# Retention also norms and turns the tokens for the quantised network, in place of a stage between them

## The diff under test

Retention gets, a chunk behind its sum into X, the statistics (VectorE, 9 and 10 steps behind the chunk's first tile), 1/deviation and shift (four small GpSimd operations, 10), the norm (four ScalarE activations, 12), the turn (four TensorE transposes into an O bank that the chunk's outputs have left, 14) and the copy to hT_all (ScalarE, 14). Its list of steps is five longer. The stage `q_front` is no longer called.

```diff
--- before.py
+++ after.py
@@ -838,7 +838,10 @@
         sc.close_block()
 
 
-def retention(core, name, weights):
+def retention(core, name, weights, hT_all):
...
@@ -879,10 +882,15 @@
         s_sum, s_centred, s_square, s_group_var = sc.sem("sum"), sc.sem("centred"), sc.sem("square"), sc.sem("group_var")
         s_group_root, s_group_rstd, s_unit = sc.sem("group_root"), sc.sem("group_rstd"), sc.sem("unit")
         s_own, s_aT, s_gated, s_out, s_done = sc.sem("own"), sc.sem("aT"), sc.sem("gated"), sc.sem("out"), sc.sem("done")
+        stats2, moments2 = sc.sb("stats2", [P, TPC, 6]), sc.sb("moments2", [P, TPC, 2])
+        rstd2, shift2 = sc.sb("rstd2", [P, TPC]), sc.sb("shift2", [P, TPC])
+        Y2 = sc.sb("normed2", [P, TPC, P])
+        s_stats2, s_moments2, s_var2, s_rstd2 = sc.sem("stats2"), sc.sem("moments2"), sc.sem("var2"), sc.sem("rstd2")
+        s_shift2, s_norm2, s_turn2, s_hT2 = sc.sem("shift2"), sc.sem("norm2"), sc.sem("turn2"), sc.sem("hT2")
         block = sc.open_block()
 
         def steps(step):
-            for s in range(-STATS, TILES + 10):
+            for s in range(-STATS, TILES + 15):
                 step(s)
 
         def tile_exists(s):
@@ -916,6 +924,18 @@
                 pool.wait_ge(s_shift, 2 * c + 1)
                 pool.tensor_tensor(shift[:, c % 2], core.const("zero"), shift[:, c % 2], ALU.subtract).then_inc(s_shift, 1)
 
+            def deviation2(c):
+                if c > 0:
+                    pool.wait_ge(s_norm2, TPC * c)
+                pool.wait_ge(s_moments2, c + 1)
+                pool.tensor_tensor(rstd2[:], moments2[:, :, 1], core.const("eps5"), ALU.add).then_inc(s_var2, 1)
+                pool.wait_ge(s_var2, c + 1)
+                pool.tensor_tensor(rstd2[:], rstd2[:], core.const("mhalf"), ALU.pow).then_inc(s_rstd2, 1)
+                pool.wait_ge(s_rstd2, c + 1)
+                pool.tensor_tensor(shift2[:], moments2[:, :, 0], rstd2[:], ALU.mult).then_inc(s_shift2, 1)
+                pool.wait_ge(s_shift2, 2 * c + 1)
+                pool.tensor_tensor(shift2[:], core.const("zero"), shift2[:], ALU.subtract).then_inc(s_shift2, 1)
+
             def sum_keys(c):
                 pool.wait_ge(s_term, 4 * c + 2)
                 pool.tensor_tensor(kT[:, c % 2], terms[:, 0, 0], terms[:, 0, 1], ALU.add).then_inc(s_k, 1)
@@ -944,7 +964,7 @@
                 run(s, (-3, sum_keys), (-2, sum_queries))
                 if tile_exists(s + 2):
                     heads(s + 2)
-                run(s, (6, unit), (7, open_gate), (TPC - STATS, deviation))
+                run(s, (6, unit), (7, open_gate), (TPC - STATS, deviation), (10, deviation2))
 
             steps(step)
 
@@ -973,6 +993,8 @@
                     pe.wait_ge(s_v, c + 1)
                     if c >= 2:
                         pe.wait_ge(s_centred, c - 1)
+                    if c >= 4:
+                        pe.wait_ge(s_hT2, c - 3)
                 for h in range(H):
                     for b in range(BPT):
                         rows = slice(b * S, (b + 1) * S)
@@ -1029,13 +1051,21 @@
                     last = pe.matmul(psum[:, A_BANK, t * P:(t + 1) * P], gated[:, t * P:(t + 1) * P], w("wo"), start=True, stop=True)
                 last.then_inc(s_out, 1)
 
+            def turn_next(c):
+                pe.wait_ge(s_norm2, TPC * c + TPC)
+                if c + 2 < CHUNKS:
+                    pe.wait_ge(s_centred, c + 3)
+                for t in range(TPC):
+                    last = pe.transpose(psum[:, O_BANK + c % 2, t * P:(t + 1) * P], Y2[:, t], ident)
+                last.then_inc(s_turn2, 1)
+
             def step(s):
                 if tile_exists(s):
                     scores(s)
                 run(s, (-4, keys), (-3, queries), (-2, values), (7, turn_outputs))
                 if tile_exists(s - 1):
                     weighted(s - 1)
-                run(s, (-5, turn_normed), (-4, swapped_keys), (-3, swapped_queries), (-2, gates), (8, output))
+                run(s, (-5, turn_normed), (-4, swapped_keys), (-3, swapped_queries), (-2, gates), (8, output), (14, turn_next))
 
             steps(step)
 
@@ -1079,11 +1109,23 @@
                 act.wait_ge(s_own, c + 1)
                 act.activation(aT[:], psum[:, A_BANK], ACT.Identity, bias=w("gn_b"), scale=w("gn_w")).then_inc(s_aT, 1)
 
+            def apply2(c):
+                act.wait_ge(s_shift2, 2 * c + 2)
+                if c > 0:
+                    act.wait_ge(s_turn2, c)
+                for t in range(TPC):
+                    act.activation(Y2[:, t], X[:, c * TPC + t], ACT.Identity, bias=shift2[:, t:t + 1],
+                                   scale=rstd2[:, t:t + 1]).then_inc(s_norm2, 1)
+
+            def next_out(c):
+                act.wait_ge(s_turn2, c + 1)
+                act.activation(hT_all[:, c * CHUNK:(c + 1) * CHUNK], psum[:, O_BANK + c % 2], ACT.Copy).then_inc(s_hT2, 1)
+
             def step(s):
                 run(s, (-2, values_out), (7, outputs))
                 if tile_exists(s + APPLY):
                     apply(s + APPLY)
-                run(s, (-5, normed_out), (-2, gates_out), (4, squares), (5, roots))
+                run(s, (-5, normed_out), (-2, gates_out), (4, squares), (5, roots), (12, apply2), (14, next_out))
 
             steps(step)
 
@@ -1143,6 +1185,20 @@
                 dve.wait_ge(s_out, c + 1)
                 at = X[:, c * TPC:(c + 1) * TPC]
                 dve.tensor_tensor(at, psum[:, A_BANK].rearrange("p (t c) -> p t c", c=P), at, ALU.add).then_inc(s_done, 1)
+
+            def statistics2(c):
+                dve.wait_ge(s_done, c + 1)
+                for t in range(TPC):
+                    last = dve.bn_stats(stats2[:, t], X[:, c * TPC + t])
+                last.then_inc(s_stats2, 1)
+
+            def aggregate2(c):
+                dve.wait_ge(s_stats2, c + 1)
+                if c > 0:
+                    dve.wait_ge(s_shift2, 2 * c)
+                for t in range(TPC):
+                    last = dve.bn_aggr(moments2[:, t], stats2[:, t])
+                last.then_inc(s_moments2, 1)
 
             def step(s):
                 run(s, (9, add))
@@ -1154,7 +1210,7 @@
                 run(s, (4, sums))
                 if tile_exists(s + STATS):
                     statistics(s + STATS)
-                run(s, (4, centre), (-4, lambda c: term(c, 1)), (-3, lambda c: term(c, 3)))
+                run(s, (4, centre), (-4, lambda c: term(c, 1)), (-3, lambda c: term(c, 3)), (9, statistics2), (10, aggregate2))
 
             steps(step)
         sc.close_block()
@@ -3091,7 +3147,6 @@
             cross_attention(core, name, name, hT_all, context, scale, mask)
 
         def quantised():
-            front(core, "q_front", lambda n: None, hT_all)
             quantised_ffn(core, "q_ffn", "q_ffn", hT_all)
 
         def third_self():
@@ -3126,7 +3181,7 @@
-            8: lambda: retention(core, "retention", "retention"),
+            8: lambda: retention(core, "retention", "retention", hT_all),
         }
         for n in SUBLAYERS:
             if n in steps:
```

## The computation

```python
x = x + _L2_attn_ref(_layernorm(x, axis=-1), W_Q, W_K, W_V, W_G, W_O, gn_weight, gn_bias)   # retention
x = x + _L2_ffn_ref(_layernorm(x, axis=-1), w1, b1, w2, b2)                                 # quantised network

def _L2_attn_ref(X, ...):
    Q, K, V = (einsum('bshd,hde->bhse', Xh, W) for W in (W_Q, W_K, W_V))    # 8 heads of 16
    Q, K = _xpos(Q), _xpos(K)                                               # rotation with a scale
    att = einsum('bhsd,bhtd->bhst', Q, K) * D                               # D: causal decay by gamma
    Y = einsum('bhst,bhtd->bshd', att, V)
    Yn = group norm of Y over each head's 16 channels, * gn_weight + gn_bias
    G = X @ W_G
    return G * sigmoid(G) * Yn @ W_O

def quant_act_uint8(x):                       # the first thing that _L2_ffn_ref does with its input
    s = maximum(max(x), EPS) / 255.0          # one maximum over all 4096 tokens
    q = clip(round(x / s), 0.0, 255.0) * s
```

## Baseline

| | |
|---|---|
| time, median of 3 | 4538.0 us (4530.13 to 4539.53) |
| the profiled execution's own time, and its span | 4530.94 us, 4529.1 us |
| TensorE, weight loads | 3535.1 us (78%), 2466.6 us (54%) |
| VectorE, ScalarE, GpSimd | 2810.2 (62%), 2348.1 (52%), 2329.9 us (51%) |
| mean granted TensorE clock | 0.893 |

### One profiled run, no edit

One profiled execution on the slowest core, in us unless ns is written; L12 is line 12 of the kernel. 1 busy time (PEld: TensorE's weight loads), 2 busy tenths in 40 slices (PEclk: granted clock), 3 DMA queues, 4 the chain that ended last, 5 costly groups with the idle time before them and its releaser, 6 DMA issues. The chain is left out here.

```text
span 4529.1 us, 119692 instructions
## 1 busy us (share of the span) xinstructions
PE 3535.1 (78%) x44662; PEld 2466.6 (54%) x44662; DVE 2810.2 (62%) x7222; ACT 2348.1 (52%) x5745; POOL 2329.9 (51%) x2417
## 2 busy tenths in 40 slices
PE   6999869999998289793884999975389997766736
PEld 4666546666665166462662666643156665443424
DVE  6888756666665423574344888845768886744635
ACT  5777635555554044481223777732367775634613
POOL 4555556666664433573334555543145554815633
PEclk9999979999999599895996999986589998977958
DMA  1111110000000122101221111000011111000023
GB/s 59 35 35 35 34 53 10 5 7 10 10 2 2 58 75 67 35 6 53 73 63 39 35 36 38 30 7 7 0 40 35 38 36 48 3 1 6 2 76 88
DMA packets 90229, 145.89 MB, mean 32 GB/s; under 512 B 9984, under 2 KB 66432, under 8 KB 89344
## 3 DMA queue, kind: packets, MB, share of 16 engines
q1 hardware_dynamic: 79616, 119.72, 8.2%
q0 software_dynamic: 10240, 20.99, 1.5%
HBM read 109.61 MB, written 31.06 MB: 31 GB/s over the span
## 5 line engine op out<-in xcount | busy, mean ns | idle before, releaser
L2015 POOL TENSOR_TENSOR t_cross_E<-t_cross_E,t_cross_inverse 128x1028 f32<-128x1028 f32 x128 | 243.3, 1901 | 213.4 <-DVE t_cross_inverse L2253 213.4
L2015 POOL TENSOR_TENSOR e_cross_E<-e_cross_E,e_cross_inverse 128x1028 f32<-128x1028 f32 x128 | 243.3, 1901 | 204.1 <-DVE e_cross_inverse L2253 204.1
L2015 POOL TENSOR_TENSOR a_cross_E<-a_cross_E,a_cross_inverse 128x1028 f32<-128x1028 f32 x128 | 243.3, 1901 | 204.1 <-DVE a_cross_inverse L2253 204.1
L2837 PE MATMUL l_psum<-l_ffn_w,l_hidden 128*128 128x128 f32 x1536 | 218.0, 285 | 30.7 <-POOL l_hidden L2711 30.7
L2837 PEld LDWEIGHTS l_psum<-l_ffn_w,l_hidden 128*128 128x128 f32 x1536 | 190.7, 192 | 68.7 <-POOL l_hidden L2711 41.9
L2241 DVE TENSOR_REDUCE t_cross_negtop<-t_cross_psum 128x2 f32<-128x514 f32 x256 | 165.3, 687 | 68.8 <-PE t_cross_psum L2082 68.8
L2830 PE MATMUL l_psum<-l_hT,l_ffn_w 128*128 128x512 f32 x384 | 204.4, 635 | 1.0 <-ACT l_hT L2894 0.9
L2241 DVE TENSOR_REDUCE e_cross_negtop<-e_cross_psum 128x2 f32<-128x514 f32 x256 | 165.1, 686 | 56.5 <-PE e_cross_psum L2077 56.5
L2241 DVE TENSOR_REDUCE a_cross_negtop<-a_cross_psum 128x2 f32<-128x514 f32 x256 | 165.0, 686 | 55.6 <-PE a_cross_psum L2077 55.1
L2711 POOL TENSOR_TENSOR l_hidden<-l_hidden,l_less 128x512 f32<-128x512 f32 x96 | 120.0, 1271 | 93.8 <-ACT l_hidden L2918 93.8
L2690 POOL TENSOR_SCALAR l_normed<-inner,l_moments,l_rstd 128x128 f32<-128x128 f32 x192 | 160.3, 848 | 14.8 <-POOL l_rstd L2684 14.8
(11 more groups left out here) (753 smaller groups left out, 11597.2 us busy)
## 6 DMA issues: line engine op xcount, KB each, us to landing
a_cross_context<-context SPq DMA_DIRECT2D x32, 546.0 KB, 3.5
e_cross_context<-context SPq DMA_DIRECT2D x32, 546.0 KB, 3.5
t_cross_context<-context SPq DMA_DIRECT2D x32, 546.0 KB, 3.6
u_moe_all_weights<-pack_u_moe SPq DMA_DIRECT2D x1, 5633.0 KB, 17.1
slots<-l_blank SPq DMA_DIRECT2D x6, 832.0 KB, 12.3
a_moe_x_slots<-slots SPq DMA_DIRECT2D x26, 192.0 KB
slots<-a_moe_y_slots SPq DMA_DIRECT2D x26, 192.0 KB
c_moe_x_slots<-slots SPq DMA_DIRECT2D x26, 192.0 KB
```

Source lines behind the costliest of these rows:

```text
L2015: pool.tensor_tensor(E[:, n % N], E[:, n % N], spread(inverse[:, n % 4], SK, 2), ALU.mult).then_inc(s_unit, 1)
L2837: last = pe.matmul(psum[:, D_BANK, t * P:(t + 1) * P], hidden[:, f, t * P:(t + 1) * P], c.ffn((NF + f) * P), start=(f == 0 and t == 0), st ...
```

## On the chip

Change in run time: -0.43%.

The kernel takes 4510.08 us (median of 16 runs, 4499.63 to 4516.69) beside 4532.51 us before (16 runs, 4516.8 to 4539.53). The ratio is 0.9957, with a 95% interval of 0.9948 to 0.9967: 19.5 us less, between 15.0 and 23.6. The two medians by themselves lie 22.4 us apart.

What follows compares the result with a forecast made beforehand. TensorE, busy 14.42 of 16 us, was taken as the limit of retention's body. Gain 25.8 - 7.3 - 2 = 16.5 us, less 6 in the body, is 10.5 off 4538: 4527.5 us, range 4517 to 4537.

Steps and rivals of the forecast that it cites:

- the gain: From retention's last sum to the quantised network's start: 25.8 us go, 7.3 and 2 come back, 16.5 us gross gain.
- the base: Whole kernel before the change: the forecast takes its 10.5 us off 4538 us.
- the price in retention's body: Body of retention: turns on TensorE 4 us, late decays and late roots 2 us, 6 us in all.
- the tail of one chunk: Behind retention's last sum: one chunk's chain, from statistics to copy, remains, estimated at 7.3 us.
- the longer handover to the next stage: Behind retention, before the next stage's weight load: a much longer list of semaphores to clear, 2 us more.
- every turn in full: TensorE in retention's body: about 0.65 us a chunk, 4 us for the six chunks falling there.
- late decays and roots: Retention's body: all queues are in order, so 2 us are added for late decays and late roots.
- The other engines: VectorE, ScalarE and GpSimd in retention's body: room for their added 1.3 to 2.5 us a chunk.

## Looking back

### Why the prediction was wrong

It had the direction and the mechanism of the gain, but not that of the price. It forecast 10.5 us less, with a range of 4517 to 4537 us; measured were 19.5 us less (15.0 to 23.6) and 4510.08 us.

Of the 17.4 us between the forecast 4527.5 and that median, 5.5 lie in the base: the forecast starts from 4538.0, the median of three runs, and 16 runs of the kernel before gave 4532.51. Some 5 us are the price in retention's body and 0.75 the gain, as told below. About 6 us are left, by which the medians differ more (22.4 us) than the two traces do in the stretch concerned (16.3).

**The gain: right, a little small.** The separate stage is a serial one: from the end of retention's last sum to the issue of the next weight load it was 27.25 us. With the stage simply left out, and the network's norm with it, that stretch was 3.01 us in the trace. The kernel after needs 10.00 us there, so 17.25 us come off; the prediction had 16.5. Of the two terms in it, the tail of one chunk was put at 7.3 us and measured 6.80, and the longer handover to the next stage, put down to the clearing of more semaphores, was put at 2 us and measured 1.7 (3.20 us from the last work to the next issue instead of 1.47). No run takes the clearing by itself; by the code the separate stage clears 15 semaphores, retention 34 before the change and 42 with it. The handover behind the first was 1.47 us, behind the second 3.01 (with the separate stage left out) and behind the third 3.20.

**The price in retention's body: the step that failed.** The prediction took TensorE, busy for 14.42 of 16 us, for the limit of the body, and so charged every turn in full, 0.65 us a chunk, 4 us in all, and 2 us more for late decays and roots. Measured, the time from one chunk's sum into X to the next chunk's is 14.25 us before and after, in all of four periods at full clock. And where a turn is paid in full it costs 0.44 us and not 0.65, as the two changes to the turn told below show. From retention's weight load to its last sum it took 149.01 us instead of 148.03, and 0.70 of that 0.98 us had come about by the first sum, before any of the new work runs (58.52 us behind the weight load instead of 57.82): the full clock was granted later in the stage, 0.88 on average over the 13.34 us in which the scores begin, where the kernel before had 1.00 over the 13.30 us of the same place. The later clock doesn't come from the new work either: retention as before, with the stage behind it left out, had its first sum at 58.41 us and a clock of 0.87 there. The last period, at a granted clock of 0.50, was 8.94 us in all three kernels with one turn a chunk and 8.65 or 8.66 in the two without. From the start of the first sum to the end of the last it took 90.49 us in the kernel after, 90.21 before, and 89.22 in that run with the stage left out, so the body's price is 0.3 to 1.3 us by single traces. The 6 us were about 1, and the full periods took the work for nothing.

**What the busy share had hidden.** The period isn't TensorE's work alone but a loop of round trips through TensorE, ScalarE and VectorE, with TensorE's waits between. That it is one loop is read from who waits for whom in the rows; what the runs show is where added TensorE time is free and where it is paid. The turn was put where TensorE waits for ScalarE, which still has a table load of 1.28 us and a Silu of 0.60 us to do before the outputs can be turned: the wait shrank from 0.93 to 0.49 us, and the turn of the outputs came 4.22 us behind the values' product, as before (4.23). Two changes to the turn alone show that it is this place and not idle time in general. Moved to just ahead of the turn of retention's own norm, where TensorE isn't waiting, it made each full period 0.44 us longer (14.69). Left at its place and repeated, it was free twice and cost 0.34 us the third time, and a fourth put the turn of the outputs off by 0.44 us more. A set of four transposes takes 0.44 us by the rows, so the slot holds about 1.0 us, near the 0.93 us of the wait. The Trainium skill speaks against taking TensorE's limit from this share (Perfetto Trace Analysis, "Identifying the Most-Contended Engine"): matmul busy time is no good measure of how close TensorE is to its limit, and the share of peak flops reached and the weight loads' busy share are to be used instead. This trace agrees in that the share misled, with 14.42 us of matmul but 8.68 us of weight loads in 16 us of the kernel before and room for two sets a chunk. The reason that the page gives, that pipelined instructions look smaller in the trace, would leave TensorE less room than the share says; what these runs show is that the place of the room counted more than its amount.

**The other engines: no price in the full periods either.** The norm and the copy of a chunk brought ScalarE from 9.23 to 11.39 busy us of 16, and they stand ahead of work that something waits for: the group norm's root ended 3.51 us behind the start of the sum instead of 3.02. But ScalarE's next wait was then 1.19 us instead of 1.68. The 2 us that the prediction put on late decays and roots were taken up by waits that existed already.

**Where the rest lies.** In the stretch in which the code differs the trace shows 16.3 us less, the timed runs 19.5 with 15.0 to 23.6. The two agree within the interval; the 3 us between them aren't assigned to anything. The two profiles differ by 4.3 us more outside it, 4353.8 us before and 4349.5 after, but in four further kernels, which differ in the same stretch only, the same code took 4339.2 to 4350.0 us outside their stretch, and the kernel before alone had 380.3 us from the first mixture of experts' weight load to the next sublayer's, where the five others had 374.1 to 375.7. I read that as the scatter of single executions. Retention's new parts aren't needed for an earlier start: with retention's code as before and the stage left out, retention began at 2959.4 us, beside 2961.0 in the kernel after and 2966.6 before.

**The main cause.** A stage of its own that held the path for 27.25 us is gone, and of its work only the last chunk's 6.80 us and 1.7 us of handover came back; the rest lies in waits of a period that was 14.25 us and stays 14.25 us, but for about 1 us. With the work in retention and the separate stage both in the kernel, the trace had 148.2 us to the last sum and 182.1 us from weight load to weight load, 6.8 more than before: the tail, to within 0.2 us. In time that kernel was 13.1 us slower (6.3 to 19.9), and the one with nothing in the stage's place 16.8 us faster (10.0 to 23.5) where its trace had 24.6 us less (150.64 instead of 175.28). Each is 6 to 8 us on the slow side of its trace, and whether that is more than scatter stays open; so does, by time alone, the 7 us that the traces show between the kernel after and the one with nothing in the stage's place.

### What to carry to other kernels

To price work that is added to a software pipeline, take the period between two equal events from the trace, and follow round the loop who waits for whom: what fits into a wait for another engine cost nothing here, at 90% busy too, and what stood a few instructions later was paid in full. A serial stage between two sublayers, whose input comes chunk by chunk from the pipeline ahead, cost its whole length and its handover here, 27.25 us; moved behind each chunk of that pipeline, it cost one chunk's latency, 6.80 us, a handover of 3.20 us and about 1 us in the pipeline. The share of busy time can't tell the two apart; copies of the added work, one more in each period, can, as long as the periods compared are of one kind in the kernel without them. Where single executions scatter by as much as the difference, read stretches of the trace between two fixed marks before arguing from times.

### What the runs showed of the hardware

A pipeline across four engines kept its period to 0.01 us over four chunks and two kernels, at a granted clock of 1.00, while whole executions of one kernel differed by 17 to 23 us.

ScalarE's switch from one table to another took 1.28 us by the trace, and the Silu followed 0.01 us behind its end (3058.63 plus 1.28, then 3059.92). The Trainium skill (ScalarE: Activation LUTs, "What ACT_TABLE_LOAD costs") has the same 1283 ns for the load, and about 1380 ns of drain on top for every switch; here no such stretch stands between the activation ahead, which ended at 3058.60, the load and the Silu, so for this kernel the measured 1.29 us, from the start of the load to that of the Silu, decides.

Four transposes of 128 x 128 in float32 took TensorE 0.44 us more of its queue at the full clock: the row of 4, 8, 12 and 16 of them was 0.60, 1.04, 1.47 and 1.91 us long. The row of four alone was 1.12 us at a granted clock of 0.50.
